# Criss-cross attention on eight cores: exponentials in place in the score bank, and pixel loads four lines ahead in the row half

**Trace summary.** One profiled execution on the slowest core, in us unless ns is written; L12 is line 12 of the kernel. 1 busy time (PEld: TensorE's weight loads), 2 busy tenths in 40 slices (PEclk: granted clock), 3 DMA queues, 4 the chain that ended last, 5 costly groups with the idle time before them and its releaser, 6 DMA issues.

```text
span 587.5 us, 12647 instructions; the slowest of 8 cores (570.5 to 587.5 us)
## 1 busy us (share of the span) xinstructions
PE 490.2 (83%) x4896; PEld 453.2 (77%) x4896; DVE 372.6 (63%) x851; ACT 234.5 (40%) x701; POOL 199.9 (34%) x197
## 2 busy tenths in 40 slices
PE   4889999999977978899787777898777889778797
PEld 3678787888767867788777767887677788777797
DVE  3779999969978754656465544565455546555533
ACT  4667666756657323333332123333212333331110
POOL 0736665646644422222212222222122222212241
PEclk9889999979989689988898889988888998888899
DMA  7968999987976243534355544434455354355545
GB/s 185 280 159 221 237 247 249 231 220 164 229 174 173 78 156 113 162 134 122 123 162 161 161 140 130 149 129 117 145 162 150 121 149 134 103 153 162 167 133 184
DMA packets 62682, 96.50 MB, mean 164 GB/s; under 512 B 6304, under 2 KB 43680, under 8 KB 62624
## 3 DMA queue, kind: packets, MB, share of 16 engines
q1 hardware_dynamic: 62624, 95.71, 58.6%
HBM read 76.81 MB, written 18.87 MB: 163 GB/s over the span
## 4 chain that ended last, share of the span: by engine, by line
PE 46%; DMA 34%; DVE 6%; issue 5%; POOL 4%; SPq 2%; ACT 1%; POOLq 0%; DVEq 0%; ACTq 0%
PE v_ps L369 28%; DMA y<-x_grp 24%; DMA x_turned<-x_pix 8%; PE y_ps L352 7%; PE score_bank L340 4%; POOL x_lo L665 4%; PE v_ps L352 3%; DVE y L597 3%; PE v_ps L312 1%; DMA y<-x_cols 1%; SPq L243 1%; PE v_ps L340 1%; PE y_ps L312 1%; DVE probs_turned_odd L572 1%; DVE probs_turned_even L572 1%
## 5 line engine op out<-in xcount | busy, mean ns | idle before, releaser
L369 PE MATMUL v_ps<-y_hi,wv_hi 128*128 128x384 f32 x384 | 148.1, 386 | 66.0 <-DVE y L597 66.0
L673 POOL TENSOR_TENSOR y_lo<-y,y_hi 128x384 fp32r<-128x384 f32 x96 | 95.7, 1006 | 287.7 <-ACT y_hi L484 285.7
L484 ACT CAST y_hi<-y 128x384 fp32r<-128x384 f32 x96 | 48.6, 512 | 251.2 <-PE v_ps L369 246.9
L369 PE MATMUL v_ps<-y_hi,wv_lo 128*128 128x384 f32 x384 | 140.6, 366 | 0.0
L369 PE MATMUL v_ps<-y_lo,wv_hi 128*128 128x384 f32 x384 | 140.5, 366 | 0.0
L369 PEld LDWEIGHTS v_ps<-y_hi,wv_hi 128*128 128x128 f32 x384 | 81.1, 211 | 76.7 <-DVE y L597 73.1
L590 DVE TENSOR_TENSOR y<-y_ps,y 128x384 f32<-128x384 f32 x96 | 76.4, 865 | 50.6 <-PE y_ps L352 50.6
L597 DVE SCALAR_TENSOR_TENSOR y<-v_ps,small,y 128x384 f32<-128x384 f32 x96 | 52.7, 610 | 86.1 <-DMA y<-x_grp 86.1
L572 DVE STREAM_TRANSPOSE probs_turned_even<-probs_even 32x128 f32<-32x128 f32 x315 | 94.6, 300 | 3.9
L352 PE MATMUL y_ps<-probs_turned_even,x_turned 96*64 96x96 f32 x1760 | 81.7, 250 | 1.0 <-DVE probs_turned_even L572 0.6
L352 PEld LDWEIGHTS y_ps<-probs_turned_even,x_turned 96*64 96x64 f32 x1760 | 74.8, 138 | 9.0 <-issue 7.4
(11 more groups left out here) (66 smaller groups left out, 618.0 us busy)
## 6 DMA issues: line engine op xcount, KB each, us to landing
x_turned<-x_pix SPq DMA_DIRECT2D x172, 192.0 KB, 5.7
y<-x_grp SPq DMA_DIRECT2D x24, 768.0 KB, 6.3
out<-y SPq DMA_DIRECT2D x46, 384.0 KB, 2.5
arrivals<-x_cols SPq DMA_DIRECT2D x47, 192.0 KB, 6.1
qk<-x_cols SPq DMA_DIRECT2D x28, 192.0 KB, 6.2
x_turned_last<-x_pix SPq DMA_DIRECT2D x20, 192.0 KB, 5.4
y<-x_cols SPq DMA_DIRECT2D x12, 192.0 KB, 7.3
qk_line<-x_cols SPq DMA_DIRECT2D x9, 192.0 KB, 6.4
```

The source lines that it names most:

```text
L369: mm = pe.matmul(v_ps[m][:, 0:UP], w[:, k, m * P:(m + 1) * P], ys[:, k, :], start=(k == 0 and n == 0), stop=(k == KT - 1 and n == TERMS - 1))
L484: act.copy(y_hi[:, k, :], y[:, k, group(g)]).then_inc(y_hi_done, 1)
L673: pool.tensor_tensor(y_lo[:, k, :], y[:, k, group(g)], y_hi[:, k, :].bitcast(F32), ALU.subtract)\
```

**Timings so far.**

| what | before |
|---|---|
| time, median of 2 runs | 588.91 us (587.38 to 590.44) |
| profiled execution: its own time, its span on the slowest core | 589.32 us, 587.5 us |
| spans of the 8 cores | 570.5 to 587.5 us |
| TensorE busy | 490.2 us (83%) |
| VectorE busy | 372.6 us (63%) |
| ScalarE, GpSimd busy | 234.5 us (40%), 199.9 us (34%) |
| TensorE idle before value matmuls, for the output of VectorE (L597) | 66.0 us |
| VectorE idle before the output (L597), for the residual load | 86.1 us |
| share of the residual load in the chain that ended last | 24% |

**Computes.**

```python
def _L0_conv_ref(x, wq, bq, wk, bk, wv, bv, gamma):   # x: 8 x 512 x 96 x 96, float32
    q = jnp.einsum('bchw,oc->bohw', x, wq) + bq[None, :, None, None]
    k = jnp.einsum('bchw,oc->bohw', x, wk) + bk[None, :, None, None]
    v = jnp.einsum('bchw,oc->bohw', x, wv) + bv[None, :, None, None]
    att_h = jnp.einsum('bchw,bcgw->bwhg', q, k)
    att_h = jax.nn.softmax(att_h, axis=-1)
    out_h = jnp.einsum('bcgw,bwhg->bchw', v, att_h)
    att_w = jnp.einsum('bchw,bchg->bhwg', q, k)
    att_w = jax.nn.softmax(att_w, axis=-1)
    out_w = jnp.einsum('bchg,bhwg->bchw', v, att_w)
    return gamma[0] * (out_h + out_w) + x
```

**Modification.** ScalarE writes the exponentials over the scores, in the PSUM bank where they lie, instead of into probs; VectorE's division reads the bank and writes probs. The wait for the transposes of the unit before goes from ScalarE to the division, and the scores that reuse a bank wait for the division instead of the exponentials. In the SyncE queue the turned pixels are loaded four lines ahead instead of five from g = -1 on; at g = -2 the loads stop at the line where the others begin. x_turned has four slots from there on, before and after.

```diff
@@ block.sync, row half
-                    line = (COLS + g + 2) * LINES + j + TURNED
-                    if line < UNITS * LINES:
+                    line = (COLS + g + 2) * LINES + j + (TURNED if g < -1 else TURNED - 1)
+                    if line < min(UNITS * LINES, (COLS + 2) * LINES if g < -1 else UNITS * LINES):
                         load_turned(line)
@@ scores(u)
                 if unit_before(u) is not None:
-                    pe.wait_ge(exp_done, unit_before(u) + 1)
+                    pe.wait_ge(probs_done, unit_before(u) + 1)
@@ exps(u)
                 act.wait_ge(max_done, u + 1)
-                if unit_before(u) is not None:
-                    act.wait_ge(turn_done, unit_before(u) + 1)
                 for j in range(LINES):
-                    e = act.activation(probs_of[u][:, j, :], scores_of[u][:, j, :], ACT.Exp, bias=neg_max[:, j:j + 1],
+                    e = act.activation(scores_of[u][:, j, :], scores_of[u][:, j, :], ACT.Exp, bias=neg_max[:, j:j + 1],
                                        accum_out=row_sum[:, j:j + 1])
@@ divide(u)
                 dve.wait_ge(inv_done, u + 1)
-                dve.tensor_tensor(probs_of[u][:, :, :], probs_of[u][:, :, :],
+                if unit_before(u) is not None:
+                    dve.wait_ge(turn_done, unit_before(u) + 1)
+                dve.tensor_tensor(probs_of[u][:, :, :], scores_of[u],
                                   row_inv.rearrange("h (j o) -> h j o", o=1).to_broadcast([L, LINES, L]),
                                   ALU.mult).then_inc(probs_done, 1)
```

**After the run.** Faster: a run takes 17.0% less time than it did.

| what | before | after |
|---|---|---|
| time, median | 591.3 us (10 runs) | 490.8 us (11 runs) |
| ratio | | 0.830, 95% interval 0.8265 to 0.8326 |
| profiled execution: own time, span | 589.32, 587.5 us | 488.72, 486.9 us |
| spans of the cores | 570.5 to 587.5 us | 477.4 to 486.9 us |
| TensorE busy | 490.2 us (83%) | 451.9 us (93%) |

What follows compares the result with a forecast made beforehand. The prediction took the row half's late residual load, queued behind a waiting pixel load, to set the end. 20 groups x (16.8 - 12.6) = 84 us; 589 - 84 = 505 us, range 492 to 525.

Steps and rivals of the forecast that it cites:

- What bounds the row half before: Row half: residual load queues behind a pixel load waiting for unit u+1's first mix; cycle 16.73 us, TensorE idle 66.0 us.
- The clock comes back: Row half: a fifth of the cycle at 1.2 instead of 2.4 GHz costs 1.7 us; most of it expected back.
- The size of a group: Row half, TensorE: values 8.3, mix 2.86, scores about 0.7 make 11.9 us; taken as 12.6 us for 20 groups.
- The first and the last groups: Row half: the last three groups, with no mix, and the first keep their waits; no size given.
- The exponentials in place: Both halves: division reads the bank and scores wait for it; nothing expected, nor from dropping ScalarE's wait for transposes.
- Slower through a clock that falls under busier matmuls: Row half: mean clock falls to 0.68, 11.9 us becomes 17.5, time about 603 us; slower given 0.01.

**Why the prediction had the cause right and the size too small.**

**The main cause.** The kernel became 17% faster (591.3 to 490.8 us; the forecast was 505, 492 to 525) because the residual load of a group no longer stands, in the one in-order queue of SyncE, behind a pixel load that waits for the first mix of the next unit. On another chip, turning these two issues round and leaving everything else, with pixels still five lines ahead, took the kernel from 585.2 to 492.9 us; loading four lines ahead, without the exponentials' part, took it to 490.8 us. "Four ahead" matters only because x_turned has four slots: when the residual's turn comes, the load four ahead asks for the slot of a line already mixed, the load five ahead for one not yet mixed.

**What bounds the row half before: right.** The forecast read from the chain of waits that issue of the pixel load, issue of the residual, landing, output and value matmuls follow each other in every group. The trace after has none of it between the first output and that of group 20, and TensorE's wait for the outputs went from 66.0 to 2.8 us. The forecast let the residual land ahead of the outputs, and it did, about 3 us ahead. The Trainium skill (DMA: Bandwidth & Descriptors, Anatomy of one DMA) says that a semaphore wait happens on the issuing sequencer, before dispatch. The trace agrees: the residual was issued 0.39 us after the pixel load whose wait had ended, at 392.67 after 392.28.

**The clock comes back: right, and fully.** The forecast took the mean clock of 0.90 as a loss of 1.7 us per group, from matmuls at 1.2 instead of 2.4 GHz, caused by idle time, and expected most of it back. All came back: 1.00 through the row half. Of the 96.0 us won over 20 groups, 62.2 were waiting and 33.8 the clock, 1.7 a group: the same matmuls took 275.40 us before and 241.55 after. With the residual load held back so that about half the wait returned (30.1 us over 20 groups), the matmuls took 251.03 us, the clock stood at 0.98 and the kernel took 525.6 us. So the clock's loss answers to the idle time, and between these figures it grows faster than it. The Trainium skill (TensorE: Matmul & The Clock Gate, HAM oscillation) describes the same course, a wait for a load in each step that sends the array back to the half rate. The trace with half the wait agrees in part: in the group before which TensorE idled 2.88 us the first 12 matmuls took 4.21 instead of 2.38 us, while the one after 2.68 us of idle time did not slow.

**The size of a group: the step that failed.** The forecast summed what TensorE issues to 11.9 us and then took 12.6 us, 0.7 more, with no sum behind it but the remark that VectorE's work of near 11 us a group fits barely. The group took 12.04 us: 8.58 for values, 0.68 for scores, 2.80 for the mix. VectorE was busy 37.42 of 50 us, which is 9.0 us a group, and waited 1.5 us a group for the exponentials; it then still waited 1.2 us a group for TensorE's mix, so it did not hold TensorE up. The residual was there when the outputs wanted it although the DMA share rose from 0.46 to 0.67. The allowance rested on no row. It made the forecast 0.56 x 20 = 11 us too high. With the 11.9 us as summed the same working gives 491 us, and the group as measured gives 589 - 20 x (16.84 - 12.04) = 493. The rest of the 14 us is 0.8 us for a group of 16.84 us before, taken as 16.8, and 4.6 us at the start and the end, less 2.3 us by which 589 lay below the median of 591.3.

**The first and the last groups: right for three of four.** The first and the last three groups, said to be without a mix, were to keep their waits. Group 0 still waits for its residual (5.28 us from issue to landing, ahead of the first output at 212.78), and so do the last two, 7.26 and 5.83 us of idle time on VectorE against 7.20 and 5.48 before. The third from the end has a mix and waited for no residual, before or after. The column half with group 0 gave 3.5 us and the end 1.1, 4.6 us in all, which the sum had at nothing. The cause of the 3.5 stays open: the first output stood at 206.8 to 216.2 us on the 8 cores before and at 200.9 to 212.8 after.

**The exponentials in place: nearly right.** Nothing was expected of them. Alone they gave a ratio of 0.993 (0.987 to 0.999), a gain of 0.1 to 1.3%. The scores' longer wait, for the division, does not show in a wait of its own. Whether the small gain lasts beside the other part is not shown: the loads alone gave a ratio of 0.839 (0.830 to 0.848) on one chip, both together 0.830 (0.8265 to 0.8326) on another, and the two intervals overlap.

**Slower through a clock that falls under busier matmuls: did not occur.** The forecast priced this at a mean clock of 0.68, which came from no row. The granted clock was 1.00 with TensorE busy 50.00 of 50 us, and 1.00 on all 8 cores from 230 to 430 us.

**What to carry to other kernels.**

In a queue that is served in order, list for every load the wait of the load ahead of it: one cheap prefetch that asks for a slot not yet free holds up everything behind it, and a prefetch deeper than the slots allow is of no use to itself. When TensorE waits once in each step, read the granted clock of the stretch too and count its loss as part of the wait's price, here 34 us beside 62. When the limit passes to one engine whose issue time is known from rows, take that time, and add to it only what a row shows.

**What the runs showed of the hardware that was not expected.**

The division became cheaper when it read its large input from PSUM; it writes to SBUF before and after. In the column half, VectorE's instruction with both inputs in SBUF ran beside GpSimd's subtractions and was stretched. The trace by shape and form, up to 190 us (busy us, mean ns, idle), before:

```profile
L561 DVE TENSOR_TENSOR probs_odd<-probs_odd,small 96x384 f32<-96x384 f32 x13 | 14.6, 1121 | 0.4
...
L561 DVE TENSOR_TENSOR probs_even<-probs_even,small 96x384 f32<-96x384 f32 x13 | 13.5, 1039 | 0.4
```

and after:

```profile
L561 DVE TENSOR_TENSOR probs_odd<-v_ps,small 96x384 f32<-96x384 f32 x13 | 7.2, 554 | 0.4
L561 DVE TENSOR_TENSOR probs_even<-score_bank,small 96x384 f32<-96x384 f32 x13 | 7.2, 553 | 0.4
```

A division that met a subtraction took about 1340 ns. One is seen in the timeline before, starting 0.06 us after GpSimd's:

```profile
160.99 1.00 POOL L665 TENSOR_TENSOR x_lo<-qk_line,x_hi 128x384 fp32r<-128x384 f32 x1 [0.39 <-ACT x_hi L437]
161.05 1.34 DVE L561 TENSOR_TENSOR probs_odd<-probs_odd,small 96x384 f32<-96x384 f32 x1
```

After, a division that starts 0.07 us behind a subtraction is not stretched:

```profile
159.26 1.00 POOL L665 TENSOR_TENSOR x_lo<-qk_line,x_hi 128x384 fp32r<-128x384 f32 x1 [0.39 <-ACT x_hi L437]
159.33 0.55 DVE L561 TENSOR_TENSOR probs_odd<-v_ps,small 96x384 f32<-96x384 f32 x1
```

With the scores' bank as the large input it took 552 to 556 ns each time, and GpSimd's longest subtraction fell from 1338 to 1022 ns. The Trainium skill (SBUF — State Buffer, Who interferes with whom) says that a VectorE instruction with two SBUF inputs contends with a GpSimd instruction that reads SBUF, while one with at most one SBUF input does not, outside VectorE's two-port modes. The trace agrees in that the one large input's move to PSUM took the stretching away; the small input stayed in SBUF. VectorE was relieved of 13.7 us (28.1 against 14.4), and this moved the end little: the exponentials in place alone, which bring this relief, gave 0.1 to 1.3%. The exponential itself became a little cheaper too, 301 ns on the mean when written to PSUM, against 331 to SBUF.
